# Head group 0's values first, two banks each for attention output and projections, norms as one-column matmuls

### Which function is being tuned?

```python
x = x + layernorm(attention(layernorm(x)))    # 16 causal heads of 128
x = x + layernorm(ffn(layernorm(x)))
# attention: Q = (X@Wq.T + bq)*s, K = (X@Wk.T + bk)*s, V = X@Wv.T + bv
#            softmax(causal(Q K^T)) V, then @Wo.T + bo;  s = 128**-0.25
# ffn: act_quant(x) @ weight_quant(w_up).T, square(relu(.)), then the same with w_down
#      act_quant: 8 bit by row; weight_quant: ternary, by the mean of |w|
```

### What was edited?

The first stage turns two tiles, then computes values tile by tile and places keys and queries of head 0 at tiles 3, 7, 11 and 13. The loads are put in sequence: two tiles, the values' weights, two tiles, weights of keys and queries, the rest. The weighted sums turn through two banks, and the projections through two. The norms of the next head are 16 matmuls of one column each, for keys and for queries, in a projection bank; their maxima are spread over the partitions by a matmul with a scaled identity. The slots of weight statistics and quantization skip the last unit of every query block. The core of the diff:

```diff
-QZ_SLOTS = 14 * NU - QZ_FROM
 QZ_TAIL = NT
 QZ_MAIN = NWU - QZ_TAIL
 Q1_AT = (6, 8, 10, 12)
 Q1_PUT = ((0, 3), (1, 1), (1, 3), (2, 1))
 VST = 130
 O_TR_AT = {14: 0, 15: 1, 16: 2, 17: 3}
-NORM_AT = (7, 8, 9, 10, 13, 14, 16, 17)
+K_END = ((1, 2, 4, 5), (1, 3, 5, 7))
+NORM_AT = ((6, 12, 14), (8, 16, 17))
...
+def kq0_at(t):
+
+    return {3: 0, 7: 1, 11: 2, 13: 3}.get(t)
+
+
+def norm0_at(t):
+
+    return {5: 0, 9: 1, 13: 2, 15: 3}.get(t)
+
+
+def turned_at(t):
+
+    return {11: (13,), 12: (14, 15), 13: (), 14: (), 15: ()}.get(t, (t + 2,))
+
+
+def late(hd):
+
+    return 1 if hd >= 12 else 0
+
+
+STAT_AT = [j for j in range(ST_SLOTS) if j % NU not in LAST]
+QUANT_AT = [j for j in range(QZ_FROM, 14 * NU) if j % NU not in LAST]
+
+
+def spread(slots, count, j):
+
+    if j not in slots:
+        return range(0)
+    k = slots.index(j)
+    return range(count * k // len(slots), count * (k + 1) // len(slots))
+
+
 def stat_range(j):
-    return range(NWU * j // ST_SLOTS, NWU * (j + 1) // ST_SLOTS) if j < ST_SLOTS else range(0)
+    return spread(STAT_AT, NWU, j)
 
 
 def quant_range(j):
-    k = j - QZ_FROM
-    return range(QZ_MAIN * k // QZ_SLOTS, QZ_MAIN * (k + 1) // QZ_SLOTS) if 0 <= k < QZ_SLOTS else range(0)
+    return spread(QUANT_AT, QZ_MAIN, j)
...
-    PROJ = BANK[7]
+    PROJ = [BANK[6], BANK[7]]
 
     def o_bank(k):
 
-        return BANK[4 + k % 3]
+        return BANK[4 + k % 2]
...
+            if i == 2:
+                for k in range(4):
+                    e.wait_ge(wv_ld[k], 16)
+            if i == 4:
+                e.wait_ge(wk_ld[0], 16)
+                e.wait_ge(wq_ld[0], 16)
...
+        wv_load(0)
+        e.wait_ge(x_ld[2], 16)
         wkq_load(0)
-        wv_load(0)
...
+        def square_of(h, kq, r):
+
+            if r == 0:
+                e.wait_ge(col_mm, 2 * (h - 1) + kq)
+            src = (qh if kq else kh)[h % 2]
+            e.tensor_tensor(out=sq[r][:], in0=src[:, r * 512:(r + 1) * 512],
+                            in1=src[:, r * 512:(r + 1) * 512], op=ALU.mult).then_inc(sq_done, 1)
+
+        def col_reduce(h, kq):
+
+            e.wait_ge(col_mm, 2 * (h - 1) + kq + 1)
+            e.tensor_reduce(out=kqm[:, kq:kq + 1], in_=PROJ[1][:, 0:16], axis=AX, op=ALU.max)
+            e.drain()
+            if h >= 2:
+                e.wait_ge(bc_mm, h - 1)
+            e.tensor_scalar(out=dg[:, kq * 128:(kq + 1) * 128], in0=ident[:], scalar1=kqm[:, kq:kq + 1],
+                            scalar2=None, op0=ALU.mult).then_inc(col_max, 1)
+
+        def cap_of_next(h):
+            e.wait_ge(bc_mm, h)
+            e.tensor_reduce(out=nmx[:, 2 * h:2 * h + 2],
+                            in_=PROJ[0][:, 0:256].rearrange("p (a b) -> p a b", b=128), axis=AX, op=ALU.max)
+            e.drain()
+            e.tensor_tensor(out=cap[:, h:h + 1], in0=nmx[:, 2 * h:2 * h + 1], in1=nmx[:, 2 * h + 1:2 * h + 2],
+                            op=ALU.mult).then_inc(cap_done, 1)
...
-        for i in range(3):
+        for i in range(4):
             ln1(i)
-        for i in range(4):
+        for i in range(2):
             y1_out(i)
-            ln1(i + 3)
-        qk0_out(0)
         for t in range(NT):
-            if t + 4 < NT:
-                y1_out(t + 4)
-            if t + 7 < NT:
-                ln1(t + 7)
             v_out(0, t, BANK[4 + t % 2])
-            if t % 4 == 1:
+            for n in turned_at(t):
+                if n + 2 < NT:
+                    ln1(n + 2)
+                y1_out(n)
+            if norm0_at(t) is not None:
                 for n in range(2):
-                    norm_reduce(2 * (t // 4) + n, 0, 4 * n + t // 4, BANK[6 + n])
-            if t % 4 == 3 and t + 1 < NT:
-                qk0_out(t // 4 + 1)
+                    norm_reduce(2 * norm0_at(t) + n, 4 * n + norm0_at(t), BANK[6 + n])
+            if kq0_at(t) is not None:
+                qk0_out(kq0_at(t))
...
-                if hd + 1 < H and i - 1 in NORM_AT:
-                    n = NORM_AT.index(i - 1)
-                    norm_reduce(norm_index(hd + 1, n), hd + 1, n, o_bank(2 * hq + 2))
-                    if n == 7:
-                        cap_of(hd + 1)
                 if i in FIRST and hq >= 1:
                     o_out(hq - 1, 1)
                 if i in LAST:
                     o_out(hq, 0)
+                if hd + 1 < H:
+                    for kq in range(2):
+                        if i - 1 == NORM_AT[late(hd)][kq]:
+                            col_reduce(hd + 1, kq)
+                    if i - 1 == NORM_AT[late(hd)][2]:
+                        cap_of_next(hd + 1)
+                    if i - 1 in K_END[late(hd)]:
+                        r = K_END[late(hd)].index(i - 1)
+                        e.wait_ge(k_evac, kq_index(hd + 1, r) + 1)
+                        square_of(hd + 1, 0, r)
                 for c in fill_halves(hd, i):
                     if c % 2 == 1 and 8 <= c < 16:
-                        q_out(hd + 1, (c - 8) // 2, PROJ)
+                        q_out(hd + 1, (c - 8) // 2, PROJ[c // 2 % 2])
+                        e.drain()
+                        square_of(hd + 1, 1, (c - 8) // 2)
                     elif c % 2 == 1 and c >= 16:
-                        v_out(hd // 4 + 1, 4 * (hd % 4) + (c - 16) // 2, PROJ)
-                if hd + 1 < H and i + 1 in NORM_AT:
-                    n = NORM_AT.index(i + 1)
-                    if n < 4:
-                        e.wait_ge(k_evac, kq_index(hd + 1, n) + 1)
-                        square(norm_index(hd + 1, n), kh[(hd + 1) % 2], n)
-                    else:
-                        e.drain()
-                        square(norm_index(hd + 1, n), qh[(hd + 1) % 2], n - 4)
+                        v_out(hd // 4 + 1, 4 * (hd % 4) + (c - 16) // 2, PROJ[c // 2 % 2])
...
-        for t in range(4):
+        for t in range(2):
             y1_transposes(t)
-        kq0(0)
         for t in range(NT):
-            if t + 4 < NT:
-                y1_transposes(t + 4)
             e.wait_ge(y1_lo, t + 1)
             e.wait_ge(y1_hi, t + 1)
             if t >= 2:
                 e.wait_ge(v_evac, t - 1)
             v_chain(0, t, BANK[4 + t % 2], 0, DC)
-            if t % 4 == 1:
+            for n in turned_at(t):
+                y1_transposes(n)
+            if norm0_at(t) is not None:
                 for n in range(2):
-                    norm(2 * (t // 4) + n, BANK[6 + n])
-            if t % 4 == 3 and t + 1 < NT:
-                kq0(t // 4 + 1)
+                    norm(2 * norm0_at(t) + n, BANK[6 + n])
+            if kq0_at(t) is not None:
+                kq0(kq0_at(t))
...
-            if i == 0:
-                e.wait_ge(norm_max, norm_index(hd, 7) + 1)
-            if i in FIRST and qb == 3 and hd + 1 < H:
-                e.wait_ge(norm_max, norm_index(hd + 1, 3) + 1)
-            if g == QZ_FROM:
-                e.wait_ge(th_done, 1)
             for half in range(2):
                 k = 2 * hq + half
-                if i in FIRST and k >= 3:
-                    e.wait_ge(o_evac, k - 2)
+                if i in FIRST and k >= 2:
+                    e.wait_ge(o_evac, k - 1)
...
+        def chain_evac(hd, m):
+
+            if m < 4:
+                e.wait_ge(k_evac, kq_index(hd + 1, m) + 1)
+            elif m < 8:
+                e.wait_ge(q_evac, kq_index(hd + 1, m - 4) + 1)
+            else:
+                e.wait_ge(v_evac, NT + 4 * hd + m - 8 + 1)
+
+        def proj_free(hd, m):
+
+            if m >= 2:
+                chain_evac(hd, m - 2)
+            elif hd == 0:
                 e.wait_ge(norm_max, 8)
-            elif c == 0 and hd <= 12:
-                e.wait_ge(v_evac, NT + 4 * hd)
-            elif c == 0:
-                e.wait_ge(q_evac, kq_index(hd, 3) + 1)
-            elif c <= 8:
-                e.wait_ge(k_evac, kq_index(hd + 1, c // 2 - 1) + 1)
-            elif c <= 16:
-                e.wait_ge(q_evac, kq_index(hd + 1, (c - 8) // 2 - 1) + 1)
             else:
-                e.wait_ge(v_evac, NT + 4 * hd + (c - 16) // 2)
+                chain_evac(hd - 1, (12 if hd - 1 < 12 else 8) - 2 + m)
+            if m == 0 and hd >= 1:
+                e.wait_ge(cap_done, hd + 1)
+            if m == 5:
+                e.wait_ge(col_max, 2 * hd + 1)
+            if m == 9:
+                e.wait_ge(col_max, 2 * hd + 2)
+            if m == 10:
+                e.wait_ge(cap_done, hd + 2)
+            if hd == TOT_AT // NU and m == 3:
+                e.wait_ge(th_done, 1)
+
+        def norms(h, kq):
+
+            m = (3 if kq == 0 else 7)
+            chain_evac(h - 1, m)
+            if kq:
+                e.wait_ge(col_max, 2 * (h - 1) + 1)
+            for j in range(16):
+                if j % 4 == 0:
+                    e.wait_ge(sq_done, 8 * h + 4 * kq + j // 4 + 1)
+                mm = e.matmul(PROJ[1][:, j:j + 1], sq[j // 4][:, (j % 4) * 128:(j % 4 + 1) * 128], ones_bf[:, 0:1],
+                              start=(j == 0), stop=(j == 15))
```

(99 more changed lines are left out.)

### Where does the old version spend its time?

The page is one execution under the profiler, slowest core; times in us unless marked ns, Lnnn a source line. Parts: engine busy times, 40 slices in busy tenths (PEclk is TensorE's granted clock), DMA queues, the critical chain, the costliest instruction groups (busy, mean ns, idle before and its releaser), DMA issues.

```text
span 2333.0 us, 35521 instructions; the slowest of 8 cores (2318.7 to 2333.0 us)
## 1 busy us (share of the span) xinstructions
PE 2180.1 (93%) x12674; PEld 1087.2 (47%) x12674; DVE 1306.2 (56%) x2080; ACT 732.3 (31%) x913; POOL 165.3 (7%) x284
## 2 busy tenths in 40 slices
PE   3999999799998999888899999999999999999998
PEld 2544444354444444444444444454445444544443
DVE  4637777556666666674267883564256425642503
ACT  4623333233333333344532331222122112211211
POOL 0000000000000000000101010000000000000000
PEclk9999999899999999999999999999999999999999
DMA  9477687946557464865545554223422332233221
GB/s 239 134 164 245 198 242 221 225 146 166 150 149 180 146 172 142 202 183 125 163 156 178 197 193 153 73 94 122 146 73 98 124 141 73 91 116 137 73 73 73
DMA packets 102330, 348.36 MB, mean 149 GB/s; under 512 B 11632, under 2 KB 28048, under 8 KB 95888
## 3 DMA queue, kind: packets, MB, share of 16 engines
q1 hardware_dynamic: 64512, 201.36, 26.9%
q0 software_dynamic: 37648, 144.74, 23.0%
HBM read 329.27 MB, written 50.33 MB: 163 GB/s over the span
## 4 chain that ended last, share of the span: by engine, by line
PE 78%; DMA 8%; DVE 5%; issue 4%; DVEq 3%; ACT 2%; ACTq 0%; SPq 0%; POOL 0%; POOLq 0%
PE psB L965 15%; PE psA L1231 14%; PE psA L1212 12%; PE psB L974 8%; PE psB L1212 7%; DMA wbuf<-wffl 6%; PE psA L1176 6%; PE psB L1231 5%; PE psB L1064 3%; PE psA L1039 3%; PE psB L1176 2%; PE psT L1149 2%; PE psB L981 1%; ACT kh L831 1%; DVEq L581 1%
## 5 line engine op out<-in xcount | busy, mean ns | idle before, releaser
L851 ACT ACTIVATE pt<-psA,negC 128x1024 bf16<-128x1024 f32 (+1 forms) x320 | 313.5, 985 | 511.3 <-PE psA L1039 316.7
L1231 PE MATMUL psA<-wst,q2fm 128*128 128x512 fp8e4 x1536 | 336.6, 379 | 0.0
L1212 PE MATMUL psA<-wst,q1fm 128*128 128x512 fp8e4 x1280 | 280.2, 379 | 0.0
L965 PE MATMUL psB<-y_fm,wk 128*128 128x512 bf16 x1024 | 241.0, 383 | 30.3 <-ACT kh L831 11.0
L965 PE MATMUL psB<-y_fm,wq 128*128 128x512 bf16 x1024 | 244.9, 388 | 13.6 <-ACT kh L831 6.6
L974 PE MATMUL psB<-wv,y_fm 128*128 128x512 bf16 x1024 | 238.8, 379 | 7.6 <-DVE qh L548 5.9
L1231 PEld LDWEIGHTS psA<-wst,q2fm 128*128 128x128 bf16 x1536 | 149.2, 98 | 175.1
L1212 PEld LDWEIGHTS psA<-wst,q1fm 128*128 128x128 bf16 x1280 | 125.1, 98 | 150.1
L1064 PEld LDWEIGHTS psB<-vg,pt 128*128 128x128 bf16 x2176 | 150.0, 99 | 85.5 <-issue 16.3
L1064 PE MATMUL psB<-vg,pt 128*128 128x129 bf16 x2176 | 177.7, 222 | 9.2 <-ACT pt L851 9.0
L572 DVE TENSOR_REDUCE wst_c<-wbuf 128x1 f32<-128x1024 f32 x128 | 153.6, 1213 | 54.1 <-DMA wbuf<-wffl 53.7
(11 more groups left out here) (119 smaller groups left out, 2167.2 us busy)
## 6 DMA issues: line engine op xcount, KB each, us to landing
wbuf<-wffl SPq DMA_DIRECT2D x256, 512.0 KB, 5.2
wst<-t_sp POOLq DMA_DIRECT2D x128, 512.0 KB, 4.5
xt<-x SPq DMA_DIRECT2D x16, 1024.0 KB, 12.9
t_sp<-tq SPq DMA_DIRECT2D x128, 128.0 KB, 3.0
xr<-x POOLq DMA_DIRECT2D x16, 1024.0 KB, 7.1
out<-hb SPq DMA_DIRECT2D x16, 1024.0 KB, 4.6
wk<-wkl POOLq DMA_DIRECT2D x16, 512.0 KB, 10.0
wq<-wql POOLq DMA_DIRECT2D x16, 512.0 KB, 9.3
```

The source lines that it names most:

```text
L851: e.activation(out=p_t[g % 3][:, 0:w], in_=S2[g % 2][:, 0:w], func=ACT.Exp, bias=negC[:, hd:hd + 1], scale=1.0).then_inc(exp_done, 1)
L965: mm = e.matmul(bank, w[:, c * 128:(c + 1) * 128], y1_fm[:, c * S + r * 512:c * S + (r + 1) * 512], start=(c == 0), stop=(c == DC - 1))
L1212: mm = e.matmul(ffn_bank(gu), q1fm[:, c * 512 + t * 128:c * 512 + (t + 1) * 128], wslice(si, c % 8), start=(c == 0), stop=(c == DC - 1))
L1231: mm = e.matmul(ffn_bank(gu), q2fm[c // 16][:, (c % 16) * 512 + t * 128:(c % 16) * 512 + (t + 1) * 128], wslice(si, c % 8), start=(c == 0) ...
```

### How long did it take before?

| What | Value |
|---|---|
| device time, median of 3 runs | 2338.65 us (2334.95 to 2339.22) |
| time of the profiled execution / its span on the slowest core | 2334.52 / 2333.0 us |
| busy on that core: TensorE, VectorE, ScalarE | 2180.1, 1306.2, 732.3 us |
| first score matmul (end of the first stage) | 141.48 us |
| TensorE busy from 860 to 930 us, granted clock | 65.33 of 70 us, 1.00 |
| TensorE busy from 300 to 370 us, share of the DMA engines | 64.93 of 70 us, 0.78 |
| a projection half: 8 matmuls of 512 columns | 1.89 us |
| one norm reduce on VectorE, 128 x 512 | 684 ns |

### What was expected?

TensorE was taken to bound the kernel, its matmuls busy for 2180.1 of 2333.0 us. Sum: 2338.65 - 42 - 5 + 9, about 2300 us; 8 in 10 between 2274 and 2330 us.

### Did it help?

The kernel now needs 3.8% less time.

The changed kernel took 2250.11 us in the median of four runs against 2337.39 us before. The ratio is 0.9624, with a 95% interval of 0.9605 to 0.9643: 87 us faster.

What follows compares the result with a forecast made beforehand.

Steps and rivals of the forecast that it cites:

- The dense work is bound by TensorE, and its waits behind evacuations are what the change takes away.: Whole kernel: TensorE matmuls busy 2180.1 of 2333.0 us; named norm and projection waits between 260 and 1400 us total 70.1 us.
- 47 us of waits come back.: TensorE waits for norms and projection banks: 42 us back, and 5 more before 260 us.
- 40.3 us to the norms: Norm matmuls waiting for VectorE's reduce and for their squares, 34.6 and 5.7 us; over half expected back.
- 29.8 us to the projection bank: Projection chains waiting for their single bank's evacuation, 15.4, 9.5 and 4.9 us; two banks would remove most.
- The tensor work itself stays.: TensorE matmuls: eight of 512 columns go, 32 of one column and a broadcast come.
- Denser statistic slots keep VectorE's waits for weight loads, so the early heads gain less.: Weighted sums in early heads: VectorE's 51.2 us of waits for weight loads stay, so those heads gain less.
- New waits and extra matmuls of 9 us.: Cost of 9 us, including first weighted sums of query blocks waiting for the previous block's last evacuation with two output banks.
- In the last head, where nothing was said to hide them: Output-bank waits: usually a projection half of 1.89 us hides them; in the last head nothing does.
- The first stage counts for nothing.: First stage: values can start some 5 us earlier, but VectorE order, weight waits and later norms offset it; nothing counted.

### Why was the prediction wrong?

The main cause of the 87 us is the second projection bank, in a kernel whose other changes make room for it. With all projections put back into one bank, and the rest of the change kept, the kernel took 2309.09 and 2311.87 us instead of 2248.88 us: about 60 us (55 by the ratios to the kernel before). Each chain of 16 matmuls then waited for ScalarE or VectorE to evacuate the chain before it, 68.0 us in 121 waits; with two banks one such wait is left, of 6.7 us. The second piece is that VectorE has no weight work in the last unit of a query block: with that work put back there alone, the kernel was 27 to 34 us slower. The one-column norms by themselves, in the kernel before, gave some 11 us. VectorE's busy time in the heads fell there as far as in the whole change (from 641.5 to 586.0 us, and to 587.4 us in the whole change), so its freed time alone isn't the gain. By going into a projection bank with two small results, the norms also let a bank pass from the norms and outputs to the projections. The pieces aren't independent, so they need not add up to 87. Two projection banks with the old norm matmuls and reduces were not run, so how much of the 60 us needs the new norms is not shown.

The forecast was 2300 us, 38.65 us faster, between 2274 and 2330 us. The direction held. The time lay below the range. The terms that failed are the price of the waits (47 us back, less 9 us of new waits and extra matmuls) and the tensor work, which was said to stay. In their place, by an estimate from the starts of all matmuls, the heads gave back 76.1 us of lost time, nearly all of it at waits, and 12.3 us of norm matmuls: 88.4 us in all.

- *The dense work is bound by TensorE, and its waits behind evacuations are what the change takes away.* This held. TensorE's idle time in the heads went from 99.0 to 48.5 us, and the 120 old norm matmuls put back without use made the heads 21.7 us longer, of 25.9 us of their issue.
- *47 us of waits come back.* Too low: less the 9 us the forecast had 38 us net, and idle time fell by 50.5 us, new waits already taken off. The reading of the names was wrong too. The prediction took the waits by their labels, 40.3 us to the norms and 29.8 us to the projection bank (35.3 us with two rows of the same view that it left out). With the norms alone made quick, the waits for the query evacuation rose from 6.4 to 31.4 us, and idle time did not fall (99.0 and 107.2 us). Of the 31.4 us, 20.4 are three waits in which VectorE was late because it waited for weight loads itself. Such waits stand before norm matmuls in the kernel before (4.85, 4.79 and 4.55 us), and the changed kernel still has three (6.68, 5.67 and 3.90 us). A second bank doesn't remove them.
- *"The tensor work itself stays."* This step failed, and it carries most of the miss, since busy time in the heads fell by 37.9 us. About 12 us are the norms, whose new matmuls the prediction had booked as a cost: 120 matmuls at 0.216 us are 25.9 us, against 480 at 0.025 us and 15 broadcasts at 0.11 us, 13.7 us in all. The run with column norms alone measured 11.0 us less busy time. More of it is hidden in the waits. A matmul of 512 columns is recorded as 0.379 us long, and in a dense chain the next one starts 0.216 us after it. So the last row before a wait counts 0.163 us as busy in which, in a dense chain, the next matmul would already run. Two timelines show it, first the kernel before, then the one after:

```profile
593.35 0.59 PE L1039 MATMUL psA<-qh,kh 128*128 128x512 bf16 x2
594.41 1.89 PE L974 MATMUL psB<-wv,y_fm 128*128 128x512 bf16 x8 [0.47 <-DVE qh L548]
```

```profile
645.38 0.59 PE L1101 MATMUL psA<-qh,kh 128*128 128x512 bf16 x2
645.81 3.62 PE L1028 MATMUL psB<-y_fm,wk 128*128 128x512 bf16 x16
```

  The recorded wait is 0.47 us, but the chain of projection matmuls started 1.06 us after the start of the two score matmuls instead of 0.43 us: the wait cost 0.63 us. The view of waits lists 123 waits of TensorE in the heads of the kernel before and 38 after; 85 times 0.163 us is 13.9 us. The rest is estimated from the starts of all matmuls in the two traces, set against the dense spacing of each shape (0.216 us at 512 columns, 0.057 us at 129). By this estimate the 88.4 us are 62.4 us at the listed waits (from 116.8 to 54.4 us; 48.0 us of it is idle time), 9.1 us at shorter delays (from 14.5 to 5.4 us; 66 of them stood before projection chains in the kernel before, none after), 4.6 us at matmuls that ran at the lower clock (from 16.6 to 12.0 us) and 12.3 us of norm matmuls. With one projection bank TensorE has 141 listed waits, 103 more than with two; at 0.163 us these are 16.8 us of the 19.3 us by which its busy time differed at the same 6297 matmuls.
- *Denser statistic slots keep VectorE's waits for weight loads, so the early heads gain less.* The waits stayed, 53.7 us before and 51.2 us after. The early heads gained hardly less: 21.4 us in heads 0 to 3, 23.2 us in 4 to 7, 28.4 us in 8 to 11. What the prediction missed is that moving the weight work is a gain: with it back in the last unit of each query block the kernel was 27 to 34 us slower. With two output banks the evacuation at a block's end must not stand behind a unit of weight quantization, some 2 us of VectorE (waits for the output banks of 40.5 us in 27, instead of 10.9 us in 12).
- *New waits and extra matmuls of 9 us.* Too low for the waits: 36.8 us of waits are left from the first score matmul to 1034 us, nearly all under new names. The sign was wrong for the matmuls, which saved 12 us. The place was wrong too. In the last head, where nothing was said to hide them, TensorE waits for ScalarE's exponential, as before, and not for output banks.
- *The first stage counts for nothing.* This held in the sum: it became 3.0 us longer in the trace, and with it put back the kernel took 2252.68 us, the same within its interval. An earlier start of the dense work, by 3.94 us, was given back by a gap of 3.16 us in it, by the transposes of two tiles (1.8 us) that had stood ahead of it, and by a wait of 1.11 us for a norm reduce.

Two rules of the Trainium skill bear on this. "Perfetto Trace Analysis", section "Matmuls", says that independent groups of matmuls should rotate through different PSUM banks, so that the evacuation of one overlaps the next; the 60 us of the second bank agree. In the Trainium skill, "TensorE: Matmul & The Clock Gate", sections "Single matmul latency" and "Back-to-back issue gap", give a latency of (398 + N)/2.4 ns and an isolated gap of N/2.4 + 2.5 ns for N columns at the higher clock, 379 and 216 ns at 512. The traces have 379 and 216 ns, and their difference is the 0.163 us a restart costs.

### What carries over to other kernels?

A wait that carries one name can cover another that ends almost as late: before adding up waits by name, ask what the same engine would wait for next if this one were gone. Price a wait of TensorE by the starts of its matmuls, not by the idle column, since every restart adds time that back-to-back matmuls hide (here 0.163 us each). Ask also what holds up the engine that empties the bank: here the longest waits were VectorE waiting for loads, and they stayed. And when a bank is given from one use to another, move the slow work of the evacuating engine away from the moments at which the smaller set of banks turns.

### What did the runs show of the hardware?

Matmuls of one column, each with a weight load of its own, follow each other at about 0.025 us: 16 of them end 0.54 us after the first begins, and one alone takes 0.163 us, so (0.54 - 0.163)/15. The Trainium skill, "TensorE: Matmul & The Clock Gate", section "Back-to-back issue gap", has an issue floor of about 25 ns for 1 to 64 columns, and the trace agrees. On VectorE the reduce of 128 x 16 took 167 ns where the one of 128 x 512 in the kernel before took 684 ns (the kernel after, 525 to 1000 us, groups by form):

```profile
L615 DVE TENSOR_REDUCE kqm<-psB 128x1 f32<-128x16 f32 x16 | 2.7, 167 | 5.4 <-PE psB L1163 5.4
```

After long waits TensorE also ran at the lower of its two clocks (1.2 instead of 2.4 GHz) for a while. In the kernel before, after waits of 4.79 and 2.63 us, most of a chain of 16 matmuls did: it took 6.35 us where it takes 3.62 us elsewhere. The granted clock was 0.74 from 430 to 450 us and 1.00 from 510 to 580 us. The kernel after, with its wait of 6.68 us at 439.29 us, has 0.74 and 1.00 in the same stretches:

```profile
438.27 0.59 PE L981 MATMUL psB<-sq,ones_bf 128*128 128x512 bf16 x1 [4.79 <-DVE sq L554]
...
442.33 6.35 PE L965 MATMUL psB<-y_fm,wq 128*128 128x512 bf16 x16 [2.63 <-DVE qh L548]
```
